# Turned probabilities leave PSUM by two engines instead of one; order of VectorE's queue in the attention stage

## The chip, the cores and the metric

The kernel runs on one core of a Trainium2 chip. The time is the device time of one execution in microseconds, taken as the median of three. One execution more was recorded by the hardware profiler, and every row below is from that one.

## The reference

The program computes two layers in fp32. The first is a recurrent layer over 8 sequences of 112 tokens and 512 channels (a scan over time per head, then a channel mix). Its output is called the latents. The second is cross-attention of the latents on a context, with 16 heads of 32 channels, then an MLP. What the change touches is this part, for each of 8 sequences:

```
h = jnp.concatenate([x, latents], axis=1)           # 375 context rows + 112 latents = 487 keys
attn = jnp.einsum('bkhd,bnhd->bhkn', q, kmat) / DH   # 112 x 487 scores per head
attn = jax.nn.softmax(attn.astype(jnp.float32), axis=-1).astype(q.dtype)
attn_out = jnp.einsum('bhkn,bnhd->bkhd', attn, v).reshape(b, k_len, H)
attn_out = attn_out @ out_w + out_b + residual
out = rmsnorm(attn_out, postnorm_w)
```

## The kernel before, in words

Each engine runs a list of instructions written by hand, in order. A wait on a semaphore holds its engine, and everything queued behind it. The program has three stages: the recurrent layer (to about 420 us), attention (about 420 to 757 us), and the MLP (to the end).

In attention, TensorE works through the sequences b = 0 to 7, and in each through four groups k = 0 to 3 of four heads (HG = 4). A step is written (b, k) here. In one step TensorE does `scores(b, k)` (four matmuls into banks 0 to 3), then a piece of the key and value product of the next sequence (`kv`, 12 matmuls, lines L1671 and L1677), then `probs_turned(b, k)`: 16 transposes (L1763), four per head, each head r again into its bank r. Then comes another `kv` piece as cover, and `weighted(b, k)` (L1785, 32 matmuls), which multiplies the turned probabilities, now in SBUF as `pts`, by the values.

In between, VectorE takes the maxima (`group_max`, L897) and ScalarE the exponentials (`exps`, L1272). After the transposes ScalarE copies all four heads from banks 0 to 3 to `pts` (`keep_turned`, L1280). `probs_turned` signals `pt_ready` head by head, every copy signals `pt_kept`, and `weighted` waits for all four. `pts` is one buffer, so a copy waits for the `weighted` of the step before (`pvh`).

Two things stand between the steps:

- In step (b, 1), from b = 1, TensorE does `mlp_input(b - 1)` just ahead of `weighted(b, 1)`: four transposes (L1426) of the normalised rows of the sequence before. It waits for a chain that begins on VectorE behind `group_max(b, 1)`: `rms_start` (L926, an add out of bank 7; L929, the sum of squares), the inverse root on GpSimd (L520), and `rms_end` (L934) on VectorE again, with the mask of the next sequence (L886) between. `real(b + 2)` decides whether a `kv` piece stands between the transposes of the probabilities and `mlp_input`: it does for b = 1 to 5, and doesn't for b = 6 and 7.
- In step (b, 3) VectorE makes the low part of the context of sequence b + 2 (`context_low`, L774, four instructions, b up to 5) and the inverse of the softmax's sums (`inverse_sums`, L903). TensorE spreads those sums over channels in bank 0 (`sums_turned`, L1773) ahead of `weighted(b, 3)`, ScalarE copies them (`keep_inverse`, L1285), and VectorE multiplies (`attention_output`, L914).

Of the kernel before, what the change touches and what calls it, by code (L numbers as in the profile page):

```python
# [14 lines left out]
NT = C // P  # L15
# [6 lines left out]
KT_ROWS = PAD // NKT  # L22
NH, DH = 16, 32
HG = P // DH
# [29 lines left out]
def build(nc, a, out):  # L54
# [3 lines left out]
    with ExitStack() as ctx:  # L58
# [146 lines left out]
        pts = room_t.take("pts", [P, HG, NKT, T])  # L205
# [32 lines left out]
        def tiles(i):  # L238
            return bank[i][:, 0:NT * T].rearrange("p (k t) -> p k t", k=NT)
# [24 lines left out]
        s = {n: sem(n) for n in names}  # L264
# [5 lines left out]
        def real(*sequences):  # L270
            return all(0 <= i < B for i in sequences)
# [348 lines left out]
        def _(dve):  # L620
            v = nc.vector
# [267 lines left out]
            def group_max(b, k, first=0, last=HG):  # L889
# [4 lines left out]
                for r in range(first, last):  # L894
# [3 lines left out]
                                           -1.0 / DH, 3e38, ALU.add, ALU.min, nmax[:, h:h + 1]  # L898
                                           ).then_inc(s["masked"], 1)

            def inverse_sums(b):
                dve.wait_ge(s["probs"], b * NH + NH)
                v.reciprocal(rsum[:, 1, :], rsum[:, 0, :]).then_inc(s["rinv"], 1)  # L903
# [12 lines left out]
            def attention_low(b):  # L916
                dve.wait_ge(s["lt_hi_ready"], b + 1)
                for k in range(NT):
                    i = v.scalar_tensor_tensor(out=lt_lo[:, k, :], in0=lt[:, k, :], scalar=V["v_b"][:, k:k + 1],
                                               in1=lt_hi[:, k, :].bitcast(F32), op0=ALU.add, op1=ALU.subtract)  # L920
                i.then_inc(s["lt_ready"], 1)
# [30 lines left out]
            def attention(b):  # L952
                if b:
                    attention_output(b - 1)
                group_max(b, 0)
                if b:
                    attention_low(b - 1)
                if b == B - 1:
                    h1_low(0)
                    h1_low(1)  # L960
                group_max(b, 1)
                if b:
                    rms_start(b - 1)
                if real(b + 1):
                    mask(b + 1)
                if b:
                    rms_end(b - 1)
                if b == 0:
                    query_latents_low(0)
                if b == 2:  # L970
                    query_latents_low(1)
                if b == B - 1:
                    w1_low(0, 0, 0)
                group_max(b, 2)
                if b == B - 1:
                    w1_low(1, 1, 1)
                group_max(b, 3)
                if real(b + 2):
                    context_low(b + 2)
                inverse_sums(b)  # L980

            mask(0)
            def split_hidden(n, g, p):
# [24 lines left out]
            for b in range(B):  # L1008
                attention(b)
# [28 lines left out]
        def _(act):  # L1038
# [236 lines left out]
            def keep_turned(b, k):  # L1275
                if b or k:
                    act.wait_ge(s["pvh"], b * NT + k)
                for r in range(HG):
                    act.wait_ge(s["pt_ready"], b * NH + k * HG + r + 1)
                    c_.copy(pts[0:KT_ROWS, r], tiles(r)[0:KT_ROWS]).then_inc(s["pt_kept"], 1)  # L1280

# [139 lines left out]
        def _(pe):  # L1421
# [344 lines left out]

            def sums_turned(b):
                pe.wait_ge(s["rinv"], b + 1)
                pe.wait_ge(s["pt_kept"], b * NH + NH - HG + 1)
                for k in range(NT):  # L1770
                    for r in range(HG):
                        p, h = r * DH, k * HG + r
                        i = t_.matmul(tiles(0)[p:p + DH, k, :], rsum[:, 1, h:h + 1].broadcast_to([T, DH]),  # L1773
                                      ident[0:T, 0:T], start=True, stop=True)
                i.then_inc(s["ri_ready"], 1)
# [182 lines left out]
```

## Time and profile before

| | us |
|---|---|
| median of three runs | 923.7 |
| the three runs | 922.58, 923.7, 927.9 |
| profiled execution | 925.07 |
| its span in the trace | 923.3 |
| TensorE busy in the span | 865.5 (94%) |
| VectorE busy | 566.5 (61%) |
| ScalarE busy | 427.2 (46%) |
| GpSimd busy | 228.6 (25%) |

The span is what the trace covers, and the profiled execution's own time lies 1.8 us above it. Busy shares are means over three stages with different limits. "Idle before" in a row is the time for which that engine did nothing ahead of the instruction, with the engine and line that ended the wait. PE is TensorE's matmuls, PEld its weight loads, DVE VectorE, ACT ScalarE, POOL GpSimd.

### The profile page before, as it was taken

The page shows a single profiled execution, that of the slowest core. Times are in us where ns is not written, and L with a number is a line of the kernel's source. Part 1 is how long each engine was busy: PE and PEld are TensorE (multiplying, and loading weights), DVE is VectorE, ACT ScalarE, POOL GpSimd, SP SyncE. Part 2 cuts the span into 40 slices and gives each one's busy share as a digit, 9 for nine tenths or more (in the row PEclk, how much of TensorE's full clock was granted, in tenths as well). Part 3 has the DMA queues.
Part 4 walks back from the last instruction along what each step waited for, and adds up shares of the span by engine and source line. Part 5 has one row for each costly group of instructions (what it writes and reads, how often), then busy time and mean ns, then how long its engine had stood idle before and what let it go on. Part 6 is the DMA issues. An engine that isn't in the chain of part 4 may idle for free.

```text
span 923.3 us, 17159 instructions
## 1 busy us (share of the span) xinstructions
PE 865.5 (94%) x6636; PEld 675.4 (73%) x6636; DVE 566.5 (61%) x1310; ACT 427.2 (46%) x963; POOL 228.6 (25%) x242
## 2 busy tenths in 40 slices
PE   6687999999999998999999999999979988999998
PEld 6566777686776765676877777877766666788987
DVE  3589999999999999443333443333334445544654
ACT  4113242423333525436657676567566682333342
POOL 3545556464646377000000000000000002000100
PEclk9978999999999999999999999999999998999999
DMA  7737655563727344004003011010500250000200
GB/s 267 180 88 210 177 148 153 140 162 105 203 70 197 90 120 115 27 1 121 8 2 91 17 47 54 9 54 9 193 17 11 92 194 0 1 0 0 81 0 34
DMA packets 44424, 80.56 MB, mean 87 GB/s; under 512 B 21485, under 2 KB 27629, under 8 KB 42558
## 3 DMA queue, kind: packets, MB, share of 16 engines
q1 hardware_dynamic: 44350, 79.55, 29.8%
q8 instruction: 49, 0.80, 0.4%
q14 instruction: 25, 0.20, 0.1%
HBM read 70.36 MB, written 9.18 MB: 86 GB/s over the span
## 4 chain that ended last, share of the span: by engine, by line
PE 40%; issue 11%; DVE 1%; DMA 1%; POOL 1%; ACT 0%; POOLq 0%
PE bank L1813 8%; PE bank L1800 7%; PE bank L1671 7%; PE bank L1677 6%; PE bank L1763 4%; PE bank L1755 2%; PE bank L1785 2%; PE bank L1705 2%; PE bank L1719 2%; DMA lat_in<-lat_scratch 1%; DVE rows_y L934 1%; PE bank L1773 0%; PE bank L1426 0%; POOL lat_in L606 0%; ACT smb L1272 0%
## 5 line engine op out<-in xcount | busy, mean ns | idle before, releaser
L897 DVE CUSTOM_DVE_ANT_0 smb<-bank,mask 112x487 f32<-112x487 f32 x128 | 78.1, 660 | 132.4 <-issue 132.3
L690 DVE TENSOR_TENSOR_SCAN scan<-bank,scan 128x448 f32<-128x448 f32 x128 | 132.0, 1073 | 6.1 <-POOL scan L546 6.1
L1432 PEld LDWEIGHTS bank<-xj,front 128*128 128x128 f32 x1024 | 119.8, 196 | 12.3 <-issue 8.1
L543 POOL TENSOR_TENSOR scan<-scan,ks 128x896 f32<-128x896 f32 x64 | 124.1, 1940 | 6.8 <-DMA scan<-v_scratch 6.7
L1432 PE MATMUL bank<-xj,front 128*128 128x112 f32 x1024 | 122.2, 280 | 3.6 <-POOL xj L534 3.6
L1272 ACT ACTIVATE smb<-smb,nmax 112x487 f32<-112x487 f32 x128 | 88.3, 691 | 68.4 <-DVE nmax L897 68.0
L520 POOL TENSOR_TENSOR small<-small,neghalf 112x1 f32<-112x1 f32 x24 | 13.5, 562 | 380.9 <-DVE small L929 289.0
L697 DVE TENSOR_TENSOR scan<-scan,bank 128x896 f32<-128x896 f32 x64 | 68.8, 1078 | 0.8
L534 POOL TENSOR_TENSOR xj<-tmp,xa 128x448 f32<-128x448 f32 x40 | 42.5, 1064 | 84.9 <-DVE tmp L659 84.9
L1763 PE MATMUL bank<-ident,smb 112*122 112x112 f32 x512 | 57.0, 264 | 3.9 <-ACT smb L1272 3.7
L1763 PEld LDWEIGHTS bank<-ident,smb 112*122 112x122 f32 x512 | 53.1, 141 | 9.0 <-ACT smb L1272 5.0
L1280 ACT COPY pts<-bank 122x448 f32<-122x448 f32 x128 | 58.0, 534 | 0.0
L1677 PE MATMUL bank<-vw_hi,cx_hi 128*122 128x512 f32 x128 | 53.7, 419 | 0.0
L1094 ACT ACTIVATE bank<-ws 128x448 f32<-128x448 f32 x32 | 17.6, 549 | 76.3 <-DVE scan L690 76.2
L1671 PE MATMUL bank<-cx_hi,kw_hi 128*128 128x488 f32 x128 | 52.5, 410 | 0.0
L1813 PE MATMUL bank<-w_hi,hid_hi 128*128 128x512 f32 x112 | 45.6, 407 | 5.3 <-DVE hid_lo L988 3.0
L1677 PE MATMUL bank<-vw_lo,cx_hi 128*122 128x512 f32 x128 | 50.5, 394 | 0.0
L1677 PE MATMUL bank<-vw_hi,cx_lo 128*122 128x512 f32 x128 | 50.4, 394 | 0.0
L659 DVE SCALAR_TENSOR_TENSOR tmp<-bank,vec,sx 128x112 f32<-128x112 f32 x160 | 41.8, 325 | 12.0 <-PE bank L1473 11.7
L1671 PE MATMUL bank<-cx_lo,kw_hi 128*128 128x488 f32 x128 | 49.1, 383 | 0.0
L1671 PE MATMUL bank<-cx_hi,kw_lo 128*128 128x488 f32 x128 | 49.0, 383 | 0.0
L1800 PE MATMUL bank<-h_hi,w_hi 128*128 128x512 f32 (+1 forms) x128 | 47.2, 369 | 0.0
(194 smaller groups left out, 1771.2 us busy)
## 6 DMA issues: line engine op xcount, KB each, us to landing
scan<-v_scratch SPq DMA_DIRECT2D x64, 448.0 KB, 5.7
cx<-in_ctxt SPq DMA_DIRECT2D x8, 750.0 KB, 5.1
raw_w<-in_wbig SPq DMA_DIRECT2D x4, 1024.0 KB, 8.4
w<-in_w SPq DMA_DIRECT2D x2, 2048.0 KB, 8.4
v_scratch<-vt SPq DMA_DIRECT2D x64, 56.0 KB, 1.8
w<-in_w SPq DMA_DIRECT2D x1, 3328.0 KB, 10.7
tail<-in_wbig SPq DMA_DIRECT2D x3, 1024.0 KB, 9.6
front<-in_wbig SPq DMA_DIRECT2D x2, 1024.0 KB, 8.5
```

The lines of the kernel that those rows point to most:

```text
L543: g.tensor_tensor(buf[:, :, :], buf[:, :, :], ks[b % 2][:, k:k + 1, 0:T].broadcast_to([P, VS, T]), ALU.mult).then_inc(s["a_ready"], 1)
L690: n = v.tensor_tensor_scan(flat, decay, flat, 0.0, ALU.mult, ALU.add)
L697: v.tensor_tensor(buf[:, :, :], buf[:, :, :], rt[:, c:c + 1, :].broadcast_to([P, VS, T]), ALU.mult).then_inc(s["prod_ready"], 1)
L897: v.tensor_tensor_reduce(sm[r], bank[r][0:T, 0:NKEY], mask_b[b % 2][:, :], -1.0 / DH, 3e38, ALU.add, ALU.min, nmax[:, h:h + 1]).then_inc(s ...
L1272: c_.activation(sm[r], sm[r], ACT.Exp, bias=nmax[:, h:h + 1], scale=-1.0, accum_out=rsum[:, 0, h:h + 1]).then_inc(s["probs"], 1)
L1280: c_.copy(pts[0:KT_ROWS, r], tiles(r)[0:KT_ROWS]).then_inc(s["pt_kept"], 1)
L1432: i = t_.matmul(tiles(dst)[:, m, :], w[:, k, m * P:(m + 1) * P], x[:, k, :], start=k == 0, stop=k == NT - 1)
L1671: i = t_.matmul(dst[:, 0:PAD], w[:, k, n * P:(n + 1) * P], c[:, k, :], start=k == 0 and w is w_hi["kw"] and c is x[0], stop=k == NT - 1 an ...
L1677: i = t_.matmul(dst[0:KT_ROWS, :], c[:, k, r:r + KT_ROWS], w[:, k, :], start=k == 0 and w is w_hi["vw"] and c is x[0], stop=k == NT - 1 an ...
L1763: i = t_.transpose(tiles(r)[0:KT_ROWS, j, :], smb[:, r, j * KT_ROWS:(j + 1) * KT_ROWS], ident[0:T, 0:T])
L1800: i = t_.matmul(bank[HID_BANK[p]][:, 0:PASS_ROWS[n]], w[:, k, :], x[:, k, PASS_AT[n]:PASS_AT[n] + PASS_ROWS[n]], start=k == 0 and w is wh ...
L1813: i = t_.matmul(bank[OUT_BANK[j]][:, :], x[:, j * P:(j + 1) * P], w[:, :], start=start and x is xh and w is wh, stop=stop and x is xl)
```

## The change

ScalarE's `keep_turned` copies heads r = 0 and 1 of each group. A new `keep_turned` on VectorE copies heads 2 and 3, behind `group_max` of the same step (in step (b, 0) also behind `attention_low`), and so in step (b, 1) ahead of `rms_start`. In step (b, 3) `inverse_sums` comes first, then the two copies, then `context_low`. `sums_turned` now waits for all four copies of the last group, since bank 0 is ScalarE's and the count no longer tells whose copy came.

```
--- before.py
+++ after.py
@@ -898,6 +898,13 @@
                                            -1.0 / DH, 3e38, ALU.add, ALU.min, nmax[:, h:h + 1]
                                            ).then_inc(s["masked"], 1)
 
+            def keep_turned(b, k):
+                if b or k:
+                    dve.wait_ge(s["pvh"], b * NT + k)
+                for r in range(HG // 2, HG):
+                    dve.wait_ge(s["pt_ready"], b * NH + k * HG + r + 1)
+                    v.tensor_copy(pts[0:KT_ROWS, r], tiles(r)[0:KT_ROWS]).then_inc(s["pt_kept"], 1)
+
             def inverse_sums(b):
                 dve.wait_ge(s["probs"], b * NH + NH)
                 v.reciprocal(rsum[:, 1, :], rsum[:, 0, :]).then_inc(s["rinv"], 1)
@@ -955,10 +962,12 @@
                 group_max(b, 0)
                 if b:
                     attention_low(b - 1)
+                keep_turned(b, 0)
                 if b == B - 1:
                     h1_low(0)
                     h1_low(1)
                 group_max(b, 1)
+                keep_turned(b, 1)
                 if b:
                     rms_start(b - 1)
                 if real(b + 1):
@@ -972,12 +981,14 @@
                 if b == B - 1:
                     w1_low(0, 0, 0)
                 group_max(b, 2)
+                keep_turned(b, 2)
                 if b == B - 1:
                     w1_low(1, 1, 1)
                 group_max(b, 3)
+                inverse_sums(b)
+                keep_turned(b, 3)
                 if real(b + 2):
                     context_low(b + 2)
-                inverse_sums(b)
 
             mask(0)
             def split_hidden(n, g, p):
@@ -1275,7 +1286,7 @@
             def keep_turned(b, k):
                 if b or k:
                     act.wait_ge(s["pvh"], b * NT + k)
-                for r in range(HG):
+                for r in range(HG // 2):
                     act.wait_ge(s["pt_ready"], b * NH + k * HG + r + 1)
                     c_.copy(pts[0:KT_ROWS, r], tiles(r)[0:KT_ROWS]).then_inc(s["pt_kept"], 1)
 
@@ -1766,7 +1777,7 @@
 
             def sums_turned(b):
                 pe.wait_ge(s["rinv"], b + 1)
-                pe.wait_ge(s["pt_kept"], b * NH + NH - HG + 1)
+                pe.wait_ge(s["pt_kept"], b * NH + NH)
                 for k in range(NT):
                     for r in range(HG):
                         p, h = r * DH, k * HG + r
```

VectorE's queue in step (3, 1), before (L897 is `group_max`; L926, L929 `rms_start`; L886 the mask; L934 `rms_end`; the last row belongs to the next step):

```order
L897 ISA smb,nmax<-bank,mask_121 112x487
L897 ISA nmax 112x1
L926 TENSOR_TENSOR lat_in<-bank,lat_in 112x512 [waits latob_ready,op_ready]
L929 ISA rows_y,small<-lat_in 112x512 [waits h1T_ready,x1_ready]
L929 ISA small 112x1
L886 TENSOR_SCALAR mask_120<-mask_120 112x375 [waits mask_loaded0]
L934 TENSOR_SCALAR rows_y<-lat_in,small 112x512 [waits rstd3]
L896 MEMSET waiter 112x1 [waits s_done]
```

The same place now (L906 is the new copy; L933, L936 and L941 are `rms_start` and `rms_end` under their new line numbers):

```order
L897 ISA smb,nmax<-bank,mask_121 112x487
L897 ISA nmax 112x1
L906 COPY pts<-bank 122x448 [waits pt_ready,pvh]
L906 COPY pts<-bank 122x448 [waits pt_ready]
L933 TENSOR_TENSOR lat_in<-bank,lat_in 112x512 [waits latob_ready,op_ready]
L936 ISA rows_y,small<-lat_in 112x512 [waits h1T_ready,x1_ready]
L936 ISA small 112x1
L886 TENSOR_SCALAR mask_120<-mask_120 112x375 [waits mask_loaded0]
L941 TENSOR_SCALAR rows_y<-lat_in,small 112x512 [waits rstd3]
L896 MEMSET waiter 112x1 [waits s_done]
```

The two copies, and their wait for the transposes, stand ahead of the whole of `rms_start` and `rms_end`. It is so in all seven sequences from b = 1.

VectorE's queue at the end of step (3, 3), before (L774 is `context_low`, L903 `inverse_sums`, L914 `attention_output`):

```order
L897 ISA nmax 112x1
L774 TENSOR_TENSOR cx_lo_113<-cx_112,cx_hi_114 128x487 [waits cx_hi_ready]
L774 TENSOR_TENSOR cx_lo_113<-cx_112,cx_hi_114 128x487 x3
L903 RECIPROCAL rsum<-rsum 112x16 [waits probs]
L914 TENSOR_TENSOR lt<-bank,lt 128x448 [waits pvh,ri_kept]
```

And now:

```order
L897 ISA nmax 112x1
L910 RECIPROCAL rsum<-rsum 112x16 [waits probs]
L906 COPY pts<-bank 122x448 [waits pt_ready,pvh]
L906 COPY pts<-bank 122x448 [waits pt_ready]
L774 TENSOR_TENSOR cx_lo_113<-cx_112,cx_hi_114 128x487 [waits cx_hi_ready]
L774 TENSOR_TENSOR cx_lo_113<-cx_112,cx_hi_114 128x487 x3
L921 TENSOR_TENSOR lt<-bank,lt 128x448 [waits pvh,ri_kept]
```

`context_low` has gone behind both.

In step (7, 3), the last, VectorE's queue before, with the first low part and the first split of the MLP (L949, L986, L988):

```order
L897 ISA nmax 112x1
L903 RECIPROCAL rsum<-rsum 112x16 [waits probs]
L949 TENSOR_TENSOR w_lo_144<-w_128,w_hi_142 128x512 [waits w2_hi_ready]
L986 CAST hid_hi_139<-hid_135 128x512 [waits hid_ready]
L988 TENSOR_TENSOR hid_lo_136<-hid_135,hid_hi_139 128x512 [waits hid_hi_ready]
```

And now (L956, L997, L999 are the same three):

```order
L897 ISA nmax 112x1
L910 RECIPROCAL rsum<-rsum 112x16 [waits probs]
L906 COPY pts<-bank 122x448 [waits pt_ready,pvh]
L906 COPY pts<-bank 122x448 [waits pt_ready]
L956 TENSOR_TENSOR w_lo_144<-w_128,w_hi_142 128x512 [waits w2_hi_ready]
L997 CAST hid_hi_139<-hid_135 128x512 [waits hid_ready]
L999 TENSOR_TENSOR hid_lo_136<-hid_135,hid_hi_139 128x512 [waits hid_hi_ready]
```

Two copies stand ahead of the MLP's first low part. TensorE's list of instructions is the same in both, and ScalarE's has two copies (L1291) where it had four.

## Rows read from the trace of the kernel before

**Rows 1.** windows of the attention stage; busy us of each engine, granted clock, DMA

```profile
588.00:630.00 42.00, 41.91 (x380) 32.64 (x380) 13.84 (x59) 26.74 (x67) 1.90 (x2) 1.00 0.11 31
...
672.00:714.00 42.00, 36.48 (x341) 27.52 (x342) 15.71 (x62) 27.32 (x70) 1.90 (x2) 0.96 0.04 10
```

**Rows 2.** waits, 420 to 760 us: who waited for whom, us in total, times, longest

```profile
PE bank L1763 <- ACT smb L1272: 3.7, 1, 3.7
...
PE bank L1719 <- DVE lt_lo L919: 3.2, 2, 1.6
...
PE bank L1813 <- ACT lt L1285: 2.3, 1, 2.3
...
PE bank L1426 <- DVE rows_y L934: 1.4, 2, 0.7
...
PE bank L1785 <- ACT pts L1280: 1.4, 3, 0.9
...
DVE lt L914 <- PE bank L1785: 40.1, 7, 9.0
```

**Rows 3.** timeline of step (1, 1): start us, us, engine, line, operation

```profile
482.58 0.69 DVE L926 TENSOR_TENSOR lat_in<-bank,lat_in 112x512 f32<-112x512 f32 x1
...
482.80 1.70 PE L1763 MATMUL bank<-ident,smb 112*122 112x112 f32 x16
...
487.00 0.55 PE L1426 MATMUL bank<-ident,rows_y 112*128 112x112 f32 x4
```

**Rows 4.** timeline of step (6, 1)

```profile
697.30 0.69 DVE L926 TENSOR_TENSOR lat_in<-bank,lat_in 112x512 f32<-112x512 f32 x1
...
697.54 1.70 PE L1763 MATMUL bank<-ident,smb 112*122 112x112 f32 x16
...
699.43 0.49 DVE L934 TENSOR_SCALAR rows_y<-lat_in,small 112x512 f32<-112x512 f32 x1 [0.44 <-POOL small L520]
...
699.97 0.60 PE L1426 MATMUL bank<-ident,rows_y 112*128 112x112 f32 x4 [0.73 <-DVE rows_y L934]
...
700.80 0.97 PE L1785 MATMUL bank<-pts,vv 122*32 122x112 f32 x32 [0.23 <-ACT pts L1280]
```

**Rows 5.** timeline of step (7, 1)

```profile
740.15 0.60 PE L1426 MATMUL bank<-ident,rows_y 112*128 112x112 f32 x4 [0.69 <-DVE rows_y L934]
```

**Rows 6.** groups by shape: VectorE and ScalarE, one instruction's mean ns behind busy us

```profile
L914 DVE TENSOR_TENSOR lt<-bank,lt 128x448 f32<-128x448 f32 x8 | 5.0, 624 | 40.1 <-PE bank L1785 40.1
...
L986 DVE CAST hid_hi<-hid 128x512 fp32r<-128x512 f32 x16 | 6.8, 426 | 30.8 <-ACT hid L1387 30.8
...
L1280 ACT COPY pts<-bank 122x448 f32<-122x448 f32 x128 | 58.0, 534 | 0.0
```

**Rows 7.** timeline, VectorE in step (5, 3)

```profile
674.14 2.39 DVE L774 TENSOR_TENSOR cx_lo<-cx,cx_hi 128x487 fp32r<-128x487 f32 x4 [3.40 <-ACT cx_hi L1163]
```

**Rows 8.** windows around two stretches of idle TensorE and one low clock more

```profile
671.00:674.80 3.80, 0.20 (x1) 0.00 (x0) 0.66 (x2) 2.78 (x7) 0.00 (x0) 0.99 0.23 46
...
674.80:678.00 3.20, 3.14 (x17) 3.11 (x18) 1.99 (x5) 3.20 (x10) 0.00 (x0) 0.50 0.00 0
...
689.90:693.00 3.10, 3.10 (x18) 2.13 (x22) 0.00 (x0) 1.08 (x3) 0.00 (x0) 1.00 0.00 0
...
760.00:763.40 3.40, 3.40 (x10) 2.63 (x9) 2.62 (x8) 2.83 (x7) 0.00 (x0) 0.51 0.00 0
```

**Rows 9.** timeline of step (7, 3) and the MLP's start

```profile
753.23 1.70 PE L1763 MATMUL bank<-ident,smb 112*122 112x112 f32 x16
...
753.93 1.80 ACT L1280 COPY pts<-bank 122x448 f32<-122x448 f32 x4
...
755.75 1.28 ACT L1387 ACT_TABLE_LOAD   x1
...
755.78 0.97 PE L1785 MATMUL bank<-pts,vv 122*32 122x112 f32 x32
...
759.02 0.47 PE L1813 MATMUL bank<-w_hi,hid_hi 128*128 128x512 f32 x1 [2.26 <-ACT lt L1285]
```

More of the change, by code:

```diff
@@ L899, in group_max, with keep_turned @@
                                            ).then_inc(s["masked"], 1)
+            def keep_turned(b, k):
+                if b or k:
+                    dve.wait_ge(s["pvh"], b * NT + k)
+                for r in range(HG // 2, HG):
+                    dve.wait_ge(s["pt_ready"], b * NH + k * HG + r + 1)
+                    v.tensor_copy(pts[0:KT_ROWS, r], tiles(r)[0:KT_ROWS]).then_inc(s["pt_kept"], 1)
             def inverse_sums(b):
@@ L957, in attention @@
                     attention_low(b - 1)
+                keep_turned(b, 0)
                 if b == B - 1:
@@ L961, in attention @@
                 group_max(b, 1)
+                keep_turned(b, 1)
                 if b:
@@ L974, in attention @@
                 group_max(b, 2)
+                keep_turned(b, 2)
                 if b == B - 1:
@@ L977, in attention @@
                 group_max(b, 3)
+                inverse_sums(b)
+                keep_turned(b, 3)
                 if real(b + 2):
                     context_low(b + 2)
-                inverse_sums(b)
             mask(0)
@@ L1277, in keep_turned @@
                     act.wait_ge(s["pvh"], b * NT + k)
-                for r in range(HG):
+                for r in range(HG // 2):
                     act.wait_ge(s["pt_ready"], b * NH + k * HG + r + 1)
@@ L1768, in sums_turned @@
                 pe.wait_ge(s["rinv"], b + 1)
-                pe.wait_ge(s["pt_kept"], b * NH + NH - HG + 1)
+                pe.wait_ge(s["pt_kept"], b * NH + NH)
                 for k in range(NT):
```

## The prediction

> **What bounds the kernel now.** I read windows of the attention stage first, then the waits in it, then the timeline where a wait has a place, because the change touches no other stage. A window of sequence 4 has TensorE busy 41.91 of 42 us at a granted clock of 1.00, with VectorE at 13.84 and ScalarE at 26.74; the window of sequence 6 has TensorE at 36.48 and a clock of 0.96 [rows 1]. So for sequences 0 to 5 TensorE is the limit and the other two have room, and only sequences 6 and 7 have holes in it. The waits name the holes [rows 2]: 3.7 us for an exponential (once, in sequence 5, where ScalarE had waited for a DMA), 3.2 for the low part of the attention output, 2.3 at the start of the MLP, 1.4 for the normalised rows, and 1.4 for the copies of the turned probabilities, in three places. The copies, which the change speeds up, hold TensorE for 1.4 us in all. That is nearly all it can gain directly. What it can lose is whatever stands behind VectorE's new wait.
>
> **The copies.** 128 copies of 534 ns on ScalarE [rows 6] become 64 there and 64 on VectorE. Four in a row take 1.80 us [rows 9], so one starts every 0.42 us or so, and ScalarE is free 0.85 us sooner in each of 32 steps. For sequences 0 to 5 that is worth nothing: ScalarE is busy 26.74 of 42 us and TensorE waits for none of it.
>
> VectorE has no such copy before. From below the nearest row is a cast of 128x512 at 426 ns, from SBUF. From above it is L914, a multiply of 128x448 that reads a bank, at 624 ns [rows 6]. I take the second, since it reads PSUM and has the same number of elements. In a row, one starts some 0.07 us before the one ahead of it has ended, as in L774: four in 2.39 us, 659 ns each by its group, is one per 0.58 us [rows 7]. So a pair of copies costs VectorE 0.55 + 0.55 = 1.10 us until the next instruction starts, with 0.7 from below.
>
> The Trainium skill (VectorE: DVE Perf Modes, "Why PSUM operands drop a tier") says that an operand in PSUM holds fp32 to one element per cycle. By that rule the cast from SBUF is no model for this copy and the price lies at the upper end; by the cast alone the sum below would be 2 us smaller.
>
> **The chain that is pushed back, sequences 1 to 5.** Before, `rms_start` starts at 482.58 in step (1, 1) and TensorE's transposes of the probabilities at 482.80; `mlp_input` starts at 487.00, 4.20 us behind these transposes, with no idle time ahead of it [rows 3]. Where it is waited for, the same chain shows its length: 697.30 to 699.97 in step (6, 1), 2.67 us from `rms_start` to `mlp_input` [rows 4]. In step (1, 1) it was ready at 485.25, so 1.7 us of slack.
>
> Now the chain starts behind the two copies, and they wait for the transposes. Count from the transposes' start. They take 1.70 us [rows 3], four heads of 0.43, so head 2 is there at 1.28. With 0.05 us for the signal (L934 ends at 699.92, TensorE starts at 699.97 [rows 4]) the first copy starts at 1.33 and the second at 1.88, and `rms_start` at 2.43. The chain of 2.67 brings `mlp_input` to 5.10. Before it was 4.20: TensorE waits 0.90 us, and its four transposes then take 0.60 where they took 0.55 [rows 3, 4]. That is 0.95 us per sequence, and five of them give **+4.8**. Nothing gives it back, since TensorE is the limit there. From below: with copies that cost nothing the chain could start when the transposes have ended, 1.75, and arrive at 4.42, still 0.2 too late. So some stall is certain if the chain keeps its length. Copies at 0.36 apiece make it +0.6 each, copies at 0.66 +1.1.
>
> **Sequences 6 and 7.** Here no product stands between, and TensorE waits for this chain already: `mlp_input` starts 2.43 us behind the transposes' start (697.54 to 699.97), and step (7, 1) waits 0.69 in the same way [rows 4, 5]. Now it starts at 5.10, so 2.67 later. `weighted` was held 0.23 us more by ScalarE's copies [rows 4]; that wait goes. Net 2.4 each: **+4.8**, with 4.2 and 5.2 as ends.
>
> **What is moved or follows.** `mlp_input` frees VectorE's `lat_in`, and SP loads the next latents, then the context, behind it. Both that load and TensorE slip by the same time, so ScalarE's wait for the DMA in sequence 5 keeps its length. `context_low` (2.39 us [rows 7]) goes behind the inverse and the two copies. Behind it stands only L914, ahead of which VectorE idles 40.1 us over seven sequences [rows 2], 5.7 each; 1.1 + 2.4 = 3.5 fit into that, and the product that needs the low part comes later still: 0. `sums_turned` waits for all four copies; in sequences 0 to 6 a product covers that: 0.
>
> **Gains.** In step (7, 2) the fourth head's copy can end no sooner than one copy after its transpose, so of the longest wait for copies, 0.9 us [rows 2], only some 0.15 goes; the one in sequence 0 is worth 0.1 at most. In step (7, 3) ScalarE's four copies end at 755.73 and the table load for the MLP starts at 755.75; from it to TensorE's first MLP product run 3.27 us of one chain [rows 9]. Two copies fewer move that by 0.87. `sums_turned` itself starts later, when the last copy is there: 753.23 + 2.5 = 755.7, where the transposes end at 754.93 [rows 9]. It and `weighted` take 1.8 and still end, at 757.5, before the product can start at 758.15. Gains together: **-1.1**.
>
> **The clock.** After the wait of 3.7 us (window 671.00 to 674.80, busy 0.20) the granted clock is 0.50, that is 1.2 GHz, for the next 3.2 us, which costs 1.6 us of work at 2.4 GHz; after 1.6 us of waiting for the low part (the window at 689.90) it stays 1.00; and behind the 2.3 us ahead of the MLP it is 0.51 for 3.4 us from 760.00 [rows 2, 8]. The stalls of 0.9 us are shorter than any that was followed by a fall. The two in steps (6, 1) and (7, 1) become 3.4 us, close to the first: I take 1.5 us each, +3.0, between 0 and 3.4. The hole ahead of the MLP shrinks from 2.3 us to two of 0.7, so its low stretch most likely goes, -1.6, and others may fall otherwise since all shifts, -0.8. Together **+0.6**, between -3 and +3.4.
>
> The Trainium skill (TensorE: Matmul & The Clock Gate, "Why this matters for your kernels") advises to leave no long idle gaps between bursts of matmuls, since the clock then drops. The trace agrees for the gap of 3.7 us. Taken as it stands, it adds two low stretches and the sum would be 2.4 us above mine.
>
> **Sum.** 4.8 + 4.8 - 1.1 + 0.6 = +9.1 us. Against the profiled execution, 925.07 (span 923.3 and 1.8 around it), that is 934.2. It lies 1.4 above the median of 923.7, so the median should come to **932.8**, 1.0% slower.
>
> **Rivals.**
> - *The low clock comes twice more and no old stretch goes.* For it: 3.4 us is near the gap that brought 0.50. Against it: the hole ahead of the MLP shrinks. +8.5 + 3.4 = 11.9: 935.6.
> - *The cover in sequences 1 to 5 holds after all*, because the copies start earlier or the chain is shorter than in step (6, 1). For it: only 0.9 us is missing. Against it: the chain with free copies is still 0.2 late. It leaves +4.8 - 1.1 + 0.6 = +4.3, 928.0, which counts as no change.
> - *Not slower: ScalarE's relief decides.* Its place is the end of sequence 7, where 0.87 us of chain and a low stretch of 1.6 go, with 0.5 of copy waits elsewhere: -3.0, 920.7. It decides only if `rms_start` is not held up, so if its chain still arrives within 4.20 us of the transposes; that needs 1.5 us for transposes and copies, and the transposes alone take 1.70.
> - *The change doesn't do what it says*, and VectorE's copies come so late that `weighted` waits for them in all steps. Against it: 4.20 us pass before `weighted` needs them, and they are there at 2.5. Nothing to add but in the last step.
>
> **How the numbers follow.** This kernel's measurement tells about 0.5%, 4.6 us, from no change. My forecast has 0.66; the clock rival 0.17, slower too; the cover rival 0.11, of which most counts as the same; relief 0.03; the copies late 0.03, slower. A forecast with short copies (-2) and all low stretches gone (-3.6) is +3.5 and falls within the bound: 0.03 from the forecast's share. So slower 0.85, same 0.12, faster 0.03. The range leaves out one in ten at each end: from +4.3 to +12.8, 928.0 to 936.5.
>
> **What would show it.** 64 copies of 122x448 on VectorE near 0.6 us. TensorE's L1426 waiting for VectorE's rows in all seven sequences, five times about 0.9 us and twice 3.4, 11 us in all where it was 1.4. `rms_start` 2.4 us behind the transposes' start in every step (b, 1), where it was 0.2 ahead. A clock of 0.5 behind the stalls in (6, 1) and (7, 1). The first MLP product 0.9 us closer to the last transposes. The forecast is wrong if L1426 does not wait in sequences 1 to 5, if VectorE's copies are far from 0.6 us, or if TensorE waits for `pts` in other steps.

## The result: 1.4% slower, with the stalls where they were forecast

The changed kernel took 936.15 us (median of 935.14, 942.46, 934.41 and 937.17), the kernel before, run beside it, 923.88. The ratio is 1.0138, with an interval of 1.0106 to 1.0171. Timed again later it gave 1.0129 [1.0095, 1.0164]. So the change costs about 12 us; the forecast was 9.1.

The profiled execution took 935.14 us (span 933.3), 10.1 above the one of before (925.07). The page's first part shows what moved between engines: VectorE from 566.5 to 603.5 us, ScalarE from 427.2 to 400.1. TensorE's busy time is nearly the same (865.5 before), it only waits more. Busy time, share of the span and instructions of each engine, after:

```profile
PE 865.1 (93%) x6636; PEld 672.6 (72%) x6636; DVE 603.5 (65%) x1374; ACT 400.1 (43%) x899; POOL 228.5 (24%) x242
```

The recurrent stage did not move: attention starts at 419.0 us in both. The added lines shift the numbers: `mlp_input` is L1437 (was L1426), the transposes L1774 (L1763), `weighted` L1796 (L1785), `sums_turned` L1784 (L1773), the first MLP product L1824 (L1813), the last step of the norm L941 (L934). L906 is VectorE's copy, L1291 ScalarE's. The waits of TensorE in the attention stage, after (engine and line, what it waited for, us in all, times, longest), answer to [rows 2]:

```profile
PE bank L1437 <- DVE rows_y L941: 10.8, 7, 3.5
PE bank L1774 <- ACT smb L1283: 3.8, 1, 3.8
PE bank L1730 <- DVE lt_lo L926: 3.2, 2, 1.6
PE bank L1784 <- DVE pts L906: 1.0, 1, 1.0
PE bank L1796 <- DVE pts L906: 0.9, 1, 0.9
PE bank L1824 <- issue: 0.5, 1, 0.5
```

The wait for the normalised rows has grown from 1.4 us in two places to 10.8 in seven. The wait for the copies of the probabilities (`weighted`, L1796) goes from 1.4 in three places to 0.9 in one. The 3.7 in sequence 5 (now 3.8) and the 3.2 for the low part are as they were. The 2.3 us ahead of the MLP have become 1.0 for the sums (L1784) and 0.5.

Step (1, 1), after, in order of time (start, duration, engine, line, operation, what it waited for), answers to [rows 3]:

```profile
482.81 1.70 PE L1774 MATMUL bank<-ident,smb 112*122 112x112 f32 x16
484.23 1.16 DVE L906 COPY pts<-bank 122x448 f32<-122x448 f32 x2 [1.56 <-PE bank L1774]
485.31 0.68 DVE L933 TENSOR_TENSOR lat_in<-bank,lat_in 112x512 f32<-112x512 f32 x1
487.43 0.48 DVE L941 TENSOR_SCALAR rows_y<-lat_in,small 112x512 f32<-112x512 f32 x1 [0.44 <-POOL small L520]
487.97 0.60 PE L1437 MATMUL bank<-ident,rows_y 112*128 112x112 f32 x4 [0.79 <-DVE rows_y L941]
```

VectorE idles 1.56 us for the transposes, copies, and only then starts the chain, at 485.31, which is 2.50 us behind the start of the transposes. `mlp_input` comes at 487.97, or 5.16 behind them, where it was 4.20 [rows 3]. That is 0.96 us later. The 0.79 in the row is less, because it counts from the end of the matmul ahead, which the profile shows 0.39 us long though the next one usually starts 0.22 behind it. Distances between starts are the safer measure. Step (6, 1) answers to [rows 4]; there no product stands between:

```profile
703.37 1.70 PE L1774 MATMUL bank<-ident,smb 112*122 112x112 f32 x16
704.78 1.15 DVE L906 COPY pts<-bank 122x448 f32<-122x448 f32 x2 [1.58 <-PE bank L1774]
705.86 0.68 DVE L933 TENSOR_TENSOR lat_in<-bank,lat_in 112x512 f32<-112x512 f32 x1
707.98 0.49 DVE L941 TENSOR_SCALAR rows_y<-lat_in,small 112x512 f32<-112x512 f32 x1 [0.44 <-POOL small L520]
708.52 0.71 PE L1437 MATMUL bank<-ident,rows_y 112*128 112x112 f32 x4 [3.46 <-DVE rows_y L941]
709.16 1.72 PE L1796 MATMUL bank<-pts,vv 122*32 122x112 f32 x32
```

The stall is 3.46 us. Behind it the 32 matmuls of `weighted` take 1.72 us, against 0.97 [rows 4]: TensorE's clock has fallen. The windows show it (TensorE, its weight loads, VectorE, ScalarE and GpSimd, busy us and instructions; then granted clock, DMA share, GB/s):

```profile
704.80:708.40 3.60, 0.26 (x3) 0.05 (x1) 3.13 (x7) 0.90 (x3) 0.59 (x1) 1.00 0.01 2
708.60:712.00 3.40, 3.40 (x44) 2.10 (x44) 0.00 (x0) 1.09 (x4) 0.00 (x0) 0.54 0.26 72
749.50:756.40 6.90, 5.62 (x47) 3.38 (x48) 2.14 (x9) 1.36 (x5) 1.81 (x2) 0.53 0.54 195
771.17:812.15 40.98, 37.56 (x160) 29.34 (x161) 24.93 (x36) 15.11 (x29) 5.51 (x5) 1.00 0.00 1
```

(A low stretch below is a time with a granted clock near 0.5.) TensorE does nearly nothing from 704.80 to 708.40, and then works without a gap at a clock of 0.54, so nearly all of it at 1.2 GHz. The third row begins in the stall of step (7, 1), whose `mlp_input` starts at 750.78, and there the low clock lasts twice as long, 6.9 us. The last shows the first 41 us of the MLP at 1.00; before, the same stretch, which began at 759.02, had 0.92, with one low stretch at its start (760.00 to 763.40 [rows 8]) and another 18 us in:

```profile
777.00:780.40 3.40, 2.77 (x7) 2.19 (x8) 1.78 (x3) 0.00 (x0) 0.00 (x0) 0.52 0.00 0
759.02:800.00 40.98, 37.97 (x151) 29.79 (x152) 24.24 (x35) 14.85 (x29) 5.52 (x5) 0.92 0.00 0
```

Where the time goes is read from the starts of the same transposes in both traces (us):

| start of | before | changed | later by |
|---|---|---|---|
| transposes of (1, 1) | 482.80 | 482.81 | 0.01 |
| transposes of (1, 2) | 492.29 | 493.30 | 1.01 |
| transposes of (5, 2) | 661.80 | 666.87 | 5.07 |
| transposes of (6, 1) | 697.54 | 703.37 | 5.83 |
| transposes of (6, 2) | 705.61 | 715.43 | 9.82 |
| transposes of (7, 1) | 737.76 | 745.66 | 7.90 |
| transposes of (7, 2) | 745.84 | 758.79 | 12.95 |
| transposes of (7, 3) | 753.23 | 766.23 | 13.00 |
| first MLP product | 759.02 | 771.17 | 12.15 |

Each of the steps (1, 1) to (5, 1) costs 1.01 us, 5.06 in all. Step (6, 1) costs 3.99 and step (7, 1) 5.05, of which the stalls are about 2.4 each and the low clock the rest. What else moves is mostly the clock's too: 0.8 is lost around the wait for the DMA in step (5, 3). Between (6, 2) and (7, 1) 1.9 come back, since the trace of before has a low stretch there that this one lacks. It stands behind a wait of 1.6 us (a row of the timeline, then one of the windows):

```profile
728.57 0.48 PE L1719 MATMUL bank<-ow_hi,lt_hi 128*112 128x512 f32 x1 [1.62 <-DVE lt_lo L919]
729.30:732.70 3.40, 3.40 (x9) 2.42 (x9) 2.17 (x2) 2.26 (x3) 0.00 (x0) 0.51 0.02 5
```

The MLP stage is 2.15 us shorter (162.13 against 164.28), since its two low stretches are missing. 12.15 - 2.15 gives the 10.0 us between the spans. Of it stalls less gains are 9.0 (5.06 for the five steps, 4.8 for the stalls of the two, less 0.85 at the MLP's start), where the forecast had 4.8 + 4.8 - 1.1 = 8.5, and the clock is the remaining 1.0.

The end of sequence 7, step (7, 3), answers to [rows 9]:

```profile
766.23 1.70 PE L1774 MATMUL bank<-ident,smb 112*122 112x112 f32 x16
766.94 0.94 ACT L1291 COPY pts<-bank 122x448 f32<-122x448 f32 x2
767.65 1.16 DVE L906 COPY pts<-bank 122x448 f32<-122x448 f32 x2 [0.33 <-PE bank L1774]
767.90 1.28 ACT L1398 ACT_TABLE_LOAD   x1
768.96 0.97 PE L1784 MATMUL bank<-ident,rsum 112*32 112x112 f32 x32 [1.02 <-DVE pts L906]
...
771.17 0.47 PE L1824 MATMUL bank<-w_hi,hid_hi 128*128 128x512 f32 x1 [0.47 <-issue]
```

Here ScalarE's relief arrives: the table load starts 1.67 us behind the transposes' start (2.52 before), and the first MLP product 4.94 (5.79 before), so 0.85 sooner.

### The profile page after: what moved, and what is told of

It is laid out like the page before. It is cut to its first block, busy times and chain, and to the rows that moved or that the text cites. A ratio compares the mean times of both kernels' runs of the same rounds, so it can differ in the third digit from the quotient of the medians.

```text
span 933.3 us, 17190 instructions
## 1 busy us (share of the span) xinstructions
PE 865.1 (93%) x6636; PEld 672.6 (72%) x6636; DVE 603.5 (65%) x1374; ACT 400.1 (43%) x899; POOL 228.5 (24%) x242
## 4 chain that ended last, share of the span: by engine, by line
PE 42%; issue 38%; DVE 6%; DMA 6%; POOL 4%; ACT 2%; SPq 1%; POOLq 0%; DVEq 0%; ACTq 0%
PE bank L1443 13%; PE bank L1449 8%; PE bank L1824 8%; PE bank L1811 7%; DMA lat_in<-lat_scratch 3%; DVE scan L690 2%; PE bank L1537 2%; DMA scan<-v_scratch 1%; POOL scan L543 1%; PE bank L1554 1%; DMA staged_Wg<-in_wbig 1%; PE bank L1437 1%; POOL lat_in L606 1%; DVE rows_y L941 1%; POOL small L520 1%
## 5 line engine op out<-in xcount | busy, mean ns | idle before, releaser
L897 DVE CUSTOM_DVE_ANT_0 smb<-bank,mask 112x487 f32<-112x487 f32 x128 | 78.1, 660 | 88.9 <-issue 88.8
L906 DVE COPY pts<-bank 122x448 f32<-122x448 f32 x64 | 37.1, 619 | 39.2 <-PE bank L1774 39.0
L1774 PE MATMUL bank<-ident,smb 112*122 112x112 f32 x512 | 56.4, 262 | 4.1 <-ACT smb L1283 3.8
L1774 PEld LDWEIGHTS bank<-ident,smb 112*122 112x122 f32 x512 | 52.2, 139 | 9.6 <-ACT smb L1283 5.6
L659 DVE SCALAR_TENSOR_TENSOR tmp<-bank,vec,sx 128x112 f32<-128x112 f32 x160 | 41.8, 323 | 10.4 <-PE bank L1484 10.1
L1824 PE MATMUL bank<-w_hi,hid_hi 128*128 128x512 f32 x112 | 44.6, 398 | 3.5 <-DVE hid_lo L999 2.9
## 6 DMA issues: line engine op xcount, KB each, us to landing
tail<-in_wbig SPq DMA_DIRECT2D x3, 1024.0 KB, 10.1
```

What stands on the lines that cost most here:

```text
L897: v.tensor_tensor_reduce(sm[r], bank[r][0:T, 0:NKEY], mask_b[b % 2][:, :], -1.0 / DH, 3e38, ALU.add, ALU.min, nmax[:, h:h + 1]).then_inc(s ...
L1774: i = t_.transpose(tiles(r)[0:KT_ROWS, j, :], smb[:, r, j * KT_ROWS:(j + 1) * KT_ROWS], ident[0:T, 0:T])
L1824: i = t_.matmul(bank[OUT_BANK[j]][:, :], x[:, j * P:(j + 1) * P], w[:, :], start=start and x is xh and w is wh, stop=stop and x is xl)
```

## Experiments

Two theories stood at first. The chain theory: all of the loss is the chain of the norm that stands behind VectorE's wait, plus the clock behind the two long stalls. Its rival: splitting the copies costs by itself, wherever it stands (TensorE waits for two engines, `context_low` is late). All diffs are against the changed kernel unless one says otherwise. The runs came in three groups, each beside its own runs of the kernel before, and the range in brackets is a 95% interval. A distance from before in us is (ratio - 1) x 925.

**The changed kernel again.**

> The changed kernel once more, for the size. The theory: the two copies and their wait ahead of the normalisation chain cost 9.6 us of waits on TensorE in steps (b, 1), less 1 us of gains, and low stretches of TensorE's clock make up the rest; so the ratio to before is 1.010 to 1.015, and executions with a lower mean clock are the longer ones. The rival, that the stall alone sets the size and the clock is the same in both: a ratio of 1.009 with no more spread than before.

937.39 us (six runs, 934.5 to 942.15), ratio 1.0129 [1.0095, 1.0164]; the wait for the rows 10.9 us in seven places. The loss repeats.

**The norm's chain first, all copies split.**

```
                 group_max(b, 1)
-                keep_turned(b, 1)
                 if b:
...
                     rms_end(b - 1)
+                keep_turned(b, 1)
```

> Only in step (b, 1), VectorE's two copies stand behind rms_end and not ahead of rms_start. If the pushed-back chain is the cost: TensorE waits for rows_y 1.4 us in all, as before, and the time falls by 9 to 12 us, to a ratio to before of 0.998 to 1.001 (gains at the end of sequence 7 of 0.9 us, against 0.35 each in steps (6, 1) and (7, 1), where weighted now waits for VectorE's copies, which end 3.6 us behind the transposes' start instead of 3.25). If the copies on VectorE or their waits cost in themselves, wherever they stand: ratio 1.008 or more.

923.62 us, ratio 0.9981 [0.9960, 1.0002]. The wait for the rows is back at its size of before, though the number of copies on VectorE is the same as in the changed kernel:

```profile
PE bank L1437 <- DVE rows_y L941: 1.4, 2, 0.7
```

**Only k=1 back on ScalarE**: VectorE's call of `keep_turned(b, 1)` goes, and ScalarE copies all four heads there.

```
-                keep_turned(b, 1)
...
-                for r in range(HG // 2):
+                for r in range(HG if k == 1 else HG // 2):
```

> As the changed kernel, but in group 1 of every sequence ScalarE copies all four heads; groups 0, 2 and 3 stay split. If only step (b, 1) costs: 0 to 1.5 us under before, a ratio of 0.998 to 1.000. If the splits in the other groups cost too, or the wait of the spread sums for all four copies does: ratio over 1.003.

923.63 us, ratio 0.9985 [0.9963, 1.0008]. Both runs leave 48 and more of the 64 copies on VectorE, keep `context_low` late, and lose nothing. That refutes the rival: the place of one call makes the whole loss.

**The wait alone, no copy moved** (against the kernel before).

```
                 if b:
+                    dve.wait_ge(s["pt_ready"], b * NH + 2 * HG)
                     rms_start(b - 1)
```

> The kernel before (all four copies on ScalarE) with one wait more: VectorE waits for all transposes of step (b, 1) ahead of rms_start. It parts the wait from the copies behind it. By the prediction's sum the chain starts 1.75 us behind the transposes' start and reaches TensorE at 4.42: 0.25 us of stall in each of sequences 1 to 5 (1.2 us), and 2.0 less 0.25 in 6 and 7 (3.5): +4.7 us without the clock, ratio 1.005. If the length of the copies is what matters and the wait is hidden: ratio under 1.002.

932.81 us, ratio 1.0072 [1.0048, 1.0096], +6.7 us. TensorE's wait in the attention stage, and then `mlp_input` and `weighted` in step (6, 1), in the order of time:

```profile
PE bank L1427 <- DVE rows_y L934: 5.4, 2, 2.7
```

```profile
702.62 0.60 PE L1427 MATMUL bank<-ident,rows_y 112*128 112x112 f32 x4 [2.71 <-DVE rows_y L934]
703.16 1.72 PE L1786 MATMUL bank<-pts,vv 122*32 122x112 f32 x32
```

A wait without any work behind it costs more than half of the whole change. The two stalls explain 5.4 - 1.4 = 4.0 us, less the 0.5 for which `weighted` had waited anyway. `weighted` takes 1.72 us behind both, so both are followed by a low clock, and behind the one in (7, 1) it again lasts twice as long:

```profile
744.00:751.00 7.00, 6.49 (x49) 4.05 (x50) 2.90 (x13) 2.61 (x8) 1.26 (x1) 0.51 0.66 248
```

In sequences 1 to 5 the trace lists no idle time ahead of the matmuls, but the starts show some. Step (1, 1):

```profile
481.63 1.70 PE L1764 MATMUL bank<-ident,smb 112*122 112x112 f32 x16
486.04 0.60 PE L1427 MATMUL bank<-ident,rows_y 112*128 112x112 f32 x4
```

That is 4.41 us from the transposes to `mlp_input`, where the prediction's lower bound (copies that cost nothing) had 4.42 and the kernel before has 4.20. Each of the five steps costs about 0.26 us.

**The place split in two**: copies on VectorE only in (6, 1) and (7, 1), then only in (1, 1) to (5, 1). Everything else of the change is undone in both.

```
+            def split(b, k):
+                return k == 1 and b >= B - 2
+
             def keep_turned(b, k):
+                if not split(b, k):
+                    return
```

The other kernel has `k == 1 and 1 <= b < B - 2` there. ScalarE copies all four heads wherever VectorE copies none.

> The kernel before, with the two copies on VectorE ahead of rms_start in steps (6, 1) and (7, 1) alone; everything else stays on ScalarE. Stall: from 0.7 to 3.4 us in each of the two, less the 0.25 that weighted waited for ScalarE, 4.8 us in all. The theory adds a low stretch of the clock behind each of the two stalls of 3.4 us: low clock in the trace behind both, and a ratio of 1.007 to 1.009. The rival, no clock: 1.005.

> The kernel before, with the two copies on VectorE ahead of rms_start in steps (1, 1) to (5, 1) alone. Stall: 0.95 us in each, 4.7 us in all, too short for the clock to fall behind one: ratio 1.0045 to 1.0055, rows_y waited for five times more, 0.9 each. If shorter stalls bring low stretches too: over 1.007. With e4 it should add up to the changed kernel, 12 us, less the 1 us that the other splits gain.

The first: 932.83 us against 924.79, ratio 1.0087 [1.0061, 1.0113], +8.0 us. The second: 928.29, 1.0032 [1.0012, 1.0052], +3.0 us, less than was expected. Their sum, 11.0, is the whole change within its interval. In the first, TensorE waits 3.46 and 3.41 us, 5.5 more than before, and has a low clock behind both (`weighted` takes 1.60 and 1.72 us). From the transposes of the step to those of the next, (6, 1) costs 4.02 us more than before and (7, 1) 5.18. Step (7, 1):

```profile
743.02 1.01 PE L1439 MATMUL bank<-ident,rows_y 112*128 112x112 f32 x4 [3.41 <-DVE rows_y L946]
743.96 1.72 PE L1798 MATMUL bank<-pts,vv 122*32 122x112 f32 x32
```

In the second, step (1, 1) waits 0.79 us, and its next transposes are 1.01 late, as in the changed kernel. Over the five steps the trace loses 5.05 us, and no low clock stands behind these waits. The timing's +3.0 [1.1, 4.8] is less than that. Its runs had 31.8 us of low clock on average, and the runs of before beside them 36.0 (how this is counted stands below), which makes up for 1.3 us. That leaves 3.7, inside the interval:

```profile
PE bank L1439 <- DVE rows_y L946: 5.4, 7, 0.8
```

```profile
490.82 0.60 PE L1439 MATMUL bank<-ident,rows_y 112*128 112x112 f32 x4 [0.79 <-DVE rows_y L946]
```

**Does the clock cost something of its own?** The stalls of (6, 1) and (7, 1) are filled with spare matmuls whose result nobody reads, ahead of `mlp_input`; the first kernel has 26, the second 13.

```
+                if b >= B - 2:
+                    for _ in range(26):
+                        t_.matmul(bank[4][:, NT * T:512], head_mean[:, :], ident[:, 0:512 - NT * T], start=True,
+                                  stop=True)
                 if b:
```

> The changed kernel with 26 spare matmuls (64 columns, into unused columns of bank 4) ahead of mlp_input in steps (6, 1) and (7, 1), so that TensorE works through 3 us of the 3.4 that it would wait. The chain it waits for is untouched. If a part of the cost is the clock behind these stalls: no low stretch behind them, and 2 to 3.4 us less than the changed kernel, ratio 1.0095 to 1.011. If the clock has no part: the same as the changed kernel, 1.013.

938.14 us, ratio 1.0154 [1.0110, 1.0198]. A miss of the design: each matmul stands in the trace as two, so the filling overran the stall by some 2.4 us in each step, and the time can't be set against the changed kernel's (step (6, 1)):

```profile
707.21 5.93 PE L1858 MATMUL bank<-ident,head_mean 128*128 128x64 f32 x52
```

> As e6, with 13 spare matmuls. In e6 each spare matmul took two passes, 26 of them 5.8 us where 3.4 were to fill, so the filling itself made the stage 2.4 us longer in each of the two steps. 13 take 2.9 us and end before the chain does. If the clock behind the two stalls costs: no low stretch behind them, and 2 to 3.4 us less than the changed kernel, ratio 1.0095 to 1.011. If not: 1.013.

932.97 us against 924.93, ratio 1.0101 [1.0077, 1.0126]. Half as many fit. Step (6, 1), then the windows that hold both steps and what follows them:

```profile
706.31 3.03 PE L1858 MATMUL bank<-ident,head_mean 128*128 128x64 f32 x26
709.93 0.60 PE L1437 MATMUL bank<-ident,rows_y 112*128 112x112 f32 x4 [0.60 <-DVE rows_y L941]
710.47 0.97 PE L1796 MATMUL bank<-pts,vv 122*32 122x112 f32 x32
```

```profile
708.00:712.00 4.00, 3.40 (x56) 2.61 (x55) 1.44 (x4) 1.09 (x4) 0.59 (x1) 1.00 0.10 19
750.00:754.00 4.00, 3.45 (x49) 2.21 (x49) 1.87 (x7) 1.17 (x5) 0.15 (x2) 1.00 0.47 143
```

`mlp_input` starts as late as in the changed kernel, but `weighted` takes 0.97 us and the granted clock is 1.00. From its transposes to the next ones, (6, 1) costs 2.43 us more than before and (7, 1) 2.38: the stalls alone. In the three traces with the same stalls unfilled the two steps cost this much:

| kernel | (6, 1) | (7, 1) | together, less 4.8 |
|---|---|---|---|
| changed | 3.99 | 5.05 | 4.2 |
| changed, again | 5.34 | 3.94 | 4.5 |
| copies in (6, 1) and (7, 1) only | 4.02 | 5.18 | 4.4 |

So the clock behind the two stalls costs 4.2 to 4.5 us, not twice 1.5, since behind one of the two it stays low for some 7 us. In the second row this is step (6, 1):

```profile
706.00:713.00 7.00, 6.10 (x48) 3.75 (x49) 1.94 (x9) 1.83 (x7) 1.59 (x2) 0.53 0.12 35
```

The medians fall by 2.6 us relative to before (1.0129 to 1.0101). The intervals of the two ratios overlap, so the time alone doesn't settle it; the traces do for the two steps.

A third reading is the mean granted clock that each run reports. Low-clock time in a run is 2 x (1 - clock) x span. Over 73 runs of the kernel before it is 34.9 us on average, and the time rises 0.31 us with each us of it. Over ten runs of the changed kernel it is 41.8 on average, 6.9 more. At equal low-clock time the changed kernel stands 10.2 us above before, so by this reading the clock makes 2.1 of the 12 us. It is the lowest of the readings: its 0.31 is an average over the whole kernel, and some low stretches lie where TensorE does little. In the six runs with 13 spare matmuls the low-clock time is 29.2, less than before, so low stretches elsewhere came less often there too, and part of the 2.6 us may be theirs.

**Only the last group split** (k = 3), with `inverse_sums` ahead of it and `context_low` behind, as in the change; it tries whether the gains alone can be measured.

```
+            def split(b, k):
+                return k == 3
```

> The kernel before with only step (b, 3) changed: two copies on VectorE, inverse_sums ahead of them, context_low behind, and the spread sums waiting for all four copies. By the prediction all of it is free but for the end of sequence 7, where the first MLP product comes 0.9 us sooner and a low stretch may go: ratio 0.998 to 0.999. If the moved context_low or the wait for four copies cost in sequences 0 to 6: over 1.001.

924.02 us, ratio 0.9994 [0.9979, 1.0010]. The trace has the gain (the wait of 2.3 us ahead of the MLP replaced by 1.0 and 0.5, the first product 0.85 us closer to the last transposes), but a timing can't tell so little from nothing here.

**A version without the cost: the chain early, the copies behind it.** `rms_start` goes ahead of `group_max(b, 1)`, the copies of k = 1 behind `rms_end`.

```
-                group_max(b, 1)
-                keep_turned(b, 1)
                 if b:
                     rms_start(b - 1)
+                group_max(b, 1)
...
                     rms_end(b - 1)
+                keep_turned(b, 1)
```

> Copies split as in the changed kernel, but rms_start stands ahead of group_max(b, 1), where VectorE had waited for the scores, and the copies of step (b, 1) behind rms_end. The chain then ends before the transposes do, so no wait for rows_y in (6, 1) and (7, 1) (1.4 us less than before), weighted waits for VectorE's copies there at 2.5 us behind the transposes' start where it started at 3.25 (0.75 less each, these 1.4 included), and the end of sequence 7 gains 0.9: -2.5 to -3 us against before, ratio 0.997. If the chain first (ratio 0.998) already had all there is: no difference from it.

921.69 us (eleven runs), ratio 0.9956 [0.9940, 0.9971]: faster than before, by about 4 us, where 2.5 to 3 were expected. The wait for the rows is gone altogether. The trace shows 2.1 us of the 4 (0.63 in each of steps (6, 1) and (7, 1), and 0.85 at the MLP's start). Its runs also had 5 us less of low clock than those of before beside them, worth 1.6.

**Its first half alone**: `rms_start` early, all copies left on ScalarE (against the kernel before).

```
-                group_max(b, 1)
                 if b:
                     rms_start(b - 1)
+                group_max(b, 1)
```

> The kernel before with only rms_start put ahead of group_max(b, 1); all copies stay on ScalarE. It parts the two halves of e7 (0.9956). The wait for rows_y (1.4 us) goes, and what was 0.25 us of waiting for the copies behind it grows, since they end 3.25 us behind the transposes' start whatever the chain does: weighted moves by nearly nothing, ratio 0.999 to 1.000. If the order of the chain is the gain of e7 and the split has no part in it: 0.996.

926.23 us, ratio 1.0017 [0.9996, 1.0038]. The wait for the rows goes here too, but another takes its place. The wait for the copies, and step (6, 1):

```profile
PE bank L1785 <- ACT pts L1280: 3.3, 3, 1.3
```

```profile
699.09 1.70 PE L1763 MATMUL bank<-ident,smb 112*122 112x112 f32 x16
702.35 0.97 PE L1785 MATMUL bank<-pts,vv 122*32 122x112 f32 x32 [1.18 <-ACT pts L1280]
```

`weighted` starts 3.26 us behind the transposes, exactly as before (697.54 to 700.80 [rows 4]): ScalarE's four copies bound it, whether the rows are early or not. With early rows and shared copies it starts at 2.64. So the chain forward alone gives nothing that can be measured, the split behind the chain but not forward (the second experiment) at most 0.4%, and the two together some 4 us: the split does pay, once its wait stands behind the chain and nothing else is late.

**The same with an earlier load.** The wait of 3.7 us in sequence 5 was for a DMA. SP issues `load_context(b + 2)` ahead of the MLP's first weights instead of behind them.

```
+                if real(b + 2):
+                    load_context(b + 2)
                 if b == Q_FIRST[1]:
...
                 if real(b + 2):
-                    load_context(b + 2)
                     load_mask(b + 2)
```

> As e7, and SP issues the last context's load ahead of the MLP's first weights (3328 KB). The largest wait left in the attention stage is 3.8 us in step (5, 3), where ScalarE waits for that context. It should go, with the low stretch behind it: 3.8 to 5.5 us less than e7, ratio 0.990 to 0.992. If the context lands no sooner, or the weights now come late for the MLP: as e7.

918.10 us (seven runs, 911.27 to 919.97), ratio 0.9924 [0.9896, 0.9952], the fastest median of all, a little short of the 0.990 to 0.992 expected; its interval overlaps that of the early chain alone. The wait of 3.7 us and the low clock behind it have gone from the trace, where step (5, 3) is 5.5 us shorter than before. The largest single wait left stands in the MLP:

```profile
PE bank L1825 <- DVE hid_lo L1000: 2.9, 1, 2.9
```

## Why the prediction came out as it did

- *The bottleneck.* Right: TensorE is the limit in sequences 0 to 5, and the waits for the copies were worth next to nothing.
- *The copy's price.* Right: 64 copies of 616 ns at the median, a pair in 1.15 us, the next instruction 1.08 behind its start (1.10 forecast). The price from below was summed wrongly: a pair in 0.7 instead of 1.10 us takes 0.4 off each of seven steps, 2.8 in all, where the prediction has 2. VectorE's copies of 122x448 out of PSUM (median of 64; 609 to 627) are indeed dearer than the cast of 128x512 at 426 ns [rows 6]. The Trainium skill (VectorE: DVE Perf Modes, "Why PSUM operands drop a tier") says that an fp32 operand in PSUM goes at one element per cycle; the trace agrees, with fewer elements and 190 ns more.
- *The chain in sequences 1 to 5.* Right in mechanism and nearly in size: 5.16 us from the transposes to `mlp_input` where 5.10 was forecast, 1.01 us a step where 0.95 was, 5.06 against 4.8. The lower bound, a stall of 0.2 with free copies, was right too (0.21 with the wait alone). Split off alone the change measured +3.0 [+1.1, +4.8].
- *Steps (6, 1) and (7, 1).* Right: `mlp_input` comes 5.15 us behind the transposes where 5.10 was forecast and 2.43 was before. Less the 0.23 at `weighted` that is 2.5, where 2.4 was forecast; the run with the stalls filled shows 2.4 in both steps.
- *The gains.* The 0.87 at the start of the MLP came as 0.85. The 0.15 in step (7, 2) did not: `weighted` waits 0.94 us there for VectorE's copies, where it waited 0.9 for ScalarE's [rows 2]. VectorE's first copy there waits for the third head's transposes and starts 1.42 us behind the first of them, the second follows 0.54 later, which is no sooner than ScalarE's fourth came, and it takes longer (616 ns against 534). Nor did the 0.1 in sequence 0: `weighted` starts there at 428.19 and 437.16, where it was 428.18 and 437.15.
- *The clock.* **This is the step that failed, the term that was mis-sized, in both its parts**: +0.6 was forecast, some +3.4 was measured in the traces (2.1 by the slope of 0.31). The cost was put too low. The low clock behind (6, 1) and (7, 1) came, but as 4.2 to 4.5 us for the two and not as 3.0, because behind one of them it lasted twice as long in every trace with long stalls. The gains set against it, 1.6 for the hole ahead of the MLP and 0.8 for others, were put too high. A low stretch begins at the MLP's start in three of the five traces that have the hole of 2.3 us whole, and in none of the nine that have it split, so it does go, but it wasn't there each time. The MLP stage is 162.9 us on average in the two traces of the changed kernel and 163.8 in those five, a gain of 0.9. The 0.8 for others has nothing behind it: the low stretch at 729, which no other trace has at that place, belonged to that one execution of before. I had taken the low stretches of one execution for a property of the kernel. The profiled pair differs by 10.1, near the 9.1 forecast, and that is luck: in it 2.15 us in the MLP and 1.9 at 729 come off.
- *The reading behind it.* "After 1.6 us of waiting for the low part it stays 1.00" is true of the window at 689.90 and not of the same wait at 728.57, behind which the clock is 0.51 (the rows above). So a stall of that length had been followed by a fall, once, and the prediction left that out.
- *The rival that came true.* "The low clock comes twice more and no old stretch goes" had 0.17 and 935.6; the median is 936.15. Its sum, 8.5 + 3.4, is near the measured 9.0 + 3.4, though an old stretch did go at times and the new ones cost more than it said. Two of the four runs (937.17 and 942.46) lay above the range, which ended at 936.5: it left little room for a clock that varies by a few us from run to run. The Trainium skill (TensorE: Matmul & The Clock Gate, "Why this matters for your kernels") asks to leave no long idle gaps between matmuls. The trace agrees for 3.4 us; taken as it stands it was the better forecast.

The sum of measured terms is 5.1 + 4.8 - 0.85 + 4.3 - 0.9 = 12.4, against 11.9 to 12.8 in the two timings, whose intervals reach from 9 to 16. The 4.3 is read in three traces and its absence in the filled one; the -0.9 is an average over few traces. What the clock is worth in an average run lies between 2.1 and 3.4 and isn't settled closer.

## What to carry to other kernels

Moving work to a less busy engine also moves its *wait*: ask what is queued behind it on that engine, and put it behind whatever feeds the bounding engine. Here the same 64 copies cost 12 us in one place and, with the chain moved ahead, the two together save 4. When a stall becomes long, add the clock that falls behind it at its full price, and take nothing off for low stretches that one profile of the kernel before happens to show. Measure a stall by the distance between starts.

## What the hardware showed beside this

- A short VectorE instruction can be held for as long as GpSimd works. The last step of the norm takes 0.49 us in the steps above. In the MLP stage of the changed kernel it takes 5.21, beside GpSimd's adds, and TensorE then waits for what VectorE has next:

```profile
782.50 4.99 POOL L616 TENSOR_TENSOR lat_all<-lat_all,ob_rows 128x512 f32<-128x512 f32 x4
782.57 5.21 DVE L941 TENSOR_SCALAR rows_y<-lat_in,small 112x512 f32<-112x512 f32 x1 [0.66 <-POOL small L520]
788.90 0.50 PE L1824 MATMUL bank<-w_hi,hid_hi 128*128 128x512 f32 x1 [2.85 <-DVE hid_lo L999]
```

  VectorE's instruction ends 0.29 us behind the last of the four adds. It was so before the change too (5.22 us). The Trainium skill (SBUF — State Buffer, "SBUF: two separate sides") calls the port pair that the two share an exclusive lock: whichever starts first, a GpSimd instruction or a VectorE one of the kinds that need the pair, has it for the whole instruction, and the other is blocked. The trace agrees in that the adds started first and VectorE's was held, but it was held through four instructions, not one. No run here took the overlap away, so the cause isn't shown. The 2.85 us stay open to whoever goes on from the fastest version.
- The time of one run varies by 10 us between extremes (920.7 to 930.9 over 27 runs of the kernel before), and goes with its low-clock time at 0.31 us per us.
- How often a low clock followed a wait of TensorE, over the fourteen traces from 419 us on: a wait of 3.4 to 3.9 us, 19 times of 19 (the DMA's in thirteen traces, the two long stalls in three); 2.7 us, twice of two; 2.9 us in the MLP, nine times of fourteen; 2.3 us ahead of the MLP, three of five; 1.6 us for the low part, two of 28. The MLP stage takes 162.1 us where it has no low stretch and 163.7 where the one behind its wait of 2.9 us came. None of this was varied by itself, except that filling the two long stalls took their low clock away.
